# Gelu of the feed-forward as one ScalarE function instead of square, tanh and two VectorE products

**Profile.** How to read it: one execution, slowest core, us unless ns; L and a number is a source line. 1 busy time by engine, 2 the same in 40 slices (tenths; PEclk the granted TensorE clock), 3 DMA queues, 4 the chain that set the end, 5 groups by cost and what they waited for, 6 DMA issues and landing times. The chain is left out here.

```text
span 2411.6 us, 32185 instructions
## 1 busy us (share of the span) xinstructions
PE 1845.6 (77%) x10634; PEld 1443.9 (60%) x10634; DVE 2000.4 (83%) x5084; ACT 868.0 (36%) x1992; POOL 1351.2 (56%) x1208
## 2 busy tenths in 40 slices
PE   2455444469898989778874799999986589989996
PEld 2333233247777777665543677777764377777774
DVE  6999999669888888639974999999973599999992
ACT  4564555213232333223330243434342023323322
POOL 5433344177777777212226877777720687787760
PEclk9666666679999999989986999999998799999998
DMA  7443342174444444022316555545510655555540
GB/s 261 155 147 137 120 158 100 41 226 141 134 128 131 131 125 137 27 73 92 104 44 206 146 146 148 150 145 147 146 55 30 192 157 147 152 155 148 153 118 9
DMA packets 99671, 311.34 MB, mean 129 GB/s; under 512 B 16993, under 2 KB 27552, under 8 KB 96160
## 3 DMA queue, kind: packets, MB, share of 16 engines
q0 software_dynamic: 62400, 204.52, 29.6%
q1 hardware_dynamic: 33552, 101.16, 11.9%
q10 hardware_dynamic: 3536, 3.41, 0.4%
HBM read 274.10 MB, written 34.93 MB: 128 GB/s over the span
## 5 line engine op out<-in xcount | busy, mean ns | idle before, releaser
L955 POOL DMA_INDIRECT gathered_edges<-kv_rows,edge_source_row x780 | 856.5, 1098 | 252.9 <-issue 189.0
L1023 PE MATMUL ps_a<-gathered_edges,edge_to_node 128*128 128x264 f32 x1560 | 449.0, 413 | 151.2 <-DVE attention_pair L1197 96.5
L1023 PEld LDWEIGHTS ps_a<-gathered_edges,edge_to_node 128*128 128x128 f32 x1560 | 283.0, 202 | 203.5 <-issue 99.8
L1013 PE MATMUL ps_q<-query_parts,node_to_edge 128*128 128x256 bf16 x2340 | 336.0, 283 | 59.6 <-POOL query_parts L965 53.6
L1173 DVE TENSOR_TENSOR gathered_edges<-gathered_edges 128x512 f32<-128x512 f32 x390 | 329.2, 844 | 49.7 <-ACT gathered_edges L1115 49.6
L1069 PE MATMUL ps_o<-w_and_w,ff_hidden 128*128 128x256 f32 x1248 | 320.2, 405 | 19.6 <-DVE ff_hidden L1226 11.4
L1013 PEld LDWEIGHTS ps_q<-query_parts,node_to_edge 128*128 128x128 fp8e4 x2340 | 237.6, 102 | 138.8 <-POOL query_parts L965 54.8
L1165 DVE TENSOR_TENSOR query_times_key<-gathered_edges,ps_q 128x512 f32<-128x512 f32 x390 | 264.0, 677 | 65.0 <-PE ps_q L1013 55.9
L1057 PE MATMUL ps_w<-ff_input_transposed,w_and_w 128*128 128x256 f32 x1248 | 301.7, 386 | 3.8 <-ACT ff_input_transposed L294 3.8
L1069 PEld LDWEIGHTS ps_o<-w_and_w,ff_hidden 128*128 128x128 f32 x1248 | 253.6, 205 | 66.5 <-DVE ff_hidden L1226 15.7
L1057 PEld LDWEIGHTS ps_w<-ff_input_transposed,w_and_w 128*128 128x128 f32 x1248 | 238.1, 194 | 44.3 <-ACT ff_input_transposed L294 5.6
(11 more groups left out here) (162 smaller groups left out, 2896.8 us busy)
## 6 DMA issues: line engine op xcount, KB each, us to landing
adj_rows<-adj_in SPq DMA_DIRECT2D x26, 1664.0 KB, 7.0
kv_rows<-kv_to_store SPq DMA_DIRECT2D x78, 256.0 KB, 2.0
gathered_edges<-kv_rows,edge_source_row POOLq DMA_INDIRECT x780, 3.7
adj_transposed_in<-adj_transposed SPq DMA_DIRECT2D x26, 416.0 KB, 3.3
w_and_w<-L_w SPq DMA_DIRECT2D x6, 1024.0 KB, 10.5
adj_transposed<-adj_transposed_tile SPq DMA_DIRECT2D x13, 416.0 KB, 5.0
adj_transposed<-x_plus_bias SPq DMA_DIRECT2D x13, 416.0 KB, 4.5
x_nodes<-x_in ACTq DMA_DIRECT2D x13, 256.0 KB, 7.5
```

What stands on the lines that cost most here:

```text
L955: pool.indirect_dma_start(ring[:, k % RING, 0:2 * D], None, kv_d[table], bass.IndirectOffsetOnAxis(ap=src_row[:, k:k + 1], axis=0)).then_i ...
L1013: last = pe.matmul(ps_q[:, bank, i * D:(i + 1) * D], sel[:, t, k * P:(k + 1) * P], qs[:, t % 2, j, :], start=(j == 0), stop=(j == 2))
L1023: last = pe.matmul(ps_a[:, 0:D + HEADS], selT[:, k % 4, :], ring[:, k % RING, D:ROW], start=(k % EDGE_TILES == 0), stop=(k % EDGE_TILES == ...
```

**Starting point.**

| | us |
|---|---|
| time, median of 3 (lowest to highest) | 2414.95 (2411.35 to 2415.78) |
| the profiled execution's own time | 2413.33 |
| its span in the trace | 2411.6 |
| VectorE (DVE) busy | 2000.4 (83%) |
| TensorE (PE) busy | 1845.6 (77%) |
| GpSimd (POOL) busy | 1351.2 (56%) |
| ScalarE (ACT) busy | 868.0 (36%) |

**Task.**

```python
# layers 0, 2, 3
qkv = layer_norm(x, g1, be1) @ w_qkv                 # 8 heads of 32
attn = softmax(where(adj != 0, q @ k.T * SCALE, -inf))
x = x + (attn @ v) @ w_proj + b_proj
h2 = layer_norm(x, g2, be2)
ff = jax.nn.gelu(h2 @ w1 + b1) @ w2 + b2             # 256 -> 1024 -> 256, gelu in its tanh form
x = x + ff
```

**Change tried.** For each 256 columns of the hidden layer ScalarE read the PSUM tile twice, as Identity (h) and as Square, both with the bias. VectorE then made (h^2 + 1/0.044715) h for half of the hidden layer at a time, ScalarE took the tanh, VectorE made (1 + tanh) h, and the missing factor 0.5 was applied in the residual. Now ScalarE reads the PSUM tile once with the function `Gelu_apprx_tanh`, and VectorE has no part in it. The stages `inner` and `outer` are gone, the down projection follows sooner, and the residual is a plain addition.

```diff
-                first_down, lag = (12, 16) if with_qkv else (10, 15)
+                first_down, lag = (11, 15) if with_qkv else (9, 13)
...
-                stages = [(0, "att_turn"), (1, "project"), (2, "norm"), (5, "turn"), (6, "up_0"), (7, "up_1"), (8, "inner_0"), (8, "up_2"),
-                          (9, "outer_0"), (9, "up_3"), (10, "inner_1"), (11, "outer_1"), (first_down, "down_0"), (lag - 3, "down_1"),
+                stages = [(0, "att_turn"), (1, "project"), (2, "norm"), (5, "turn"), (6, "up_0"), (7, "up_1"), (8, "up_2"), (9, "up_3"),
+                          (first_down, "down_0"), (lag - 3, "down_1"),
                           (lag - 2, "down_2"), (lag - 1, "down_3"), (lag, "residual")] + [(lag + o, s) for o, s in after]
...
# TensorE, stages down_0 to down_3
-                            pe.wait_ge(*dve_gelu_out.at(2 * g + half))
+                            if i == 0:
+                                pe.wait_ge(*act_up_out.at(4 * g + 2 * half + 1))
...
# ScalarE, stages up_0 to up_3
-                                    act.wait_ge(*dve_gelu_out.at(2 * (g - 1) + half))
...
-                                    act.activation(ffh[:, f, :], src, ACT.Identity, bias=cols[:, cb1 + f:cb1 + f + 1])
-                                    last = act.activation(ffu[:, f, :], src, ACT.Square, bias=cols[:, cb1 + f:cb1 + f + 1])
+                                    last = act.activation(ffh[:, f, :], src, ACT.Gelu_apprx_tanh, bias=cols[:, cb1 + f:cb1 + f + 1])
...
-                            if stage in ("inner_0", "inner_1"):
-                                half = int(stage[-1])
-                                uu = ffu[:, 4 * half:4 * half + 4, :]
-                                act.wait_ge(*dve_gelu_in.at(2 * g + half))
-                                act.activation(uu, uu, ACT.Tanh, scale=GELU_SCALE * GELU_CUBE).then_inc(*act_tanh.up(2 * g + half))
...
# VectorE
-                            dve.scalar_tensor_tensor(out=uu, in0=uu, scalar=1.0 / GELU_CUBE, in1=hh, op0=ALU.add, op1=ALU.mult
-                                                     ).then_inc(*dve_gelu_in.up(2 * g + half))
...
-                            dve.scalar_tensor_tensor(out=hh, in0=uu, scalar=1.0, in1=hh, op0=ALU.add, op1=ALU.mult
-                                                     ).then_inc(*dve_gelu_out.up(2 * g + half))
...
-                            dve.scalar_tensor_tensor(out=pair_x(g), in0=ps_o[:, 1, :].rearrange("p (i n) -> p i n", i=2), scalar=0.5,
-                                                     in1=xb[:, g % 2], op0=ALU.mult, op1=ALU.add).then_inc(*dve_residual_2.up(g))
+                            dve.tensor_tensor(pair_x(g), ps_o[:, 1, :].rearrange("p (i n) -> p i n", i=2), xb[:, g % 2], ALU.add
+                                              ).then_inc(*dve_residual_2.up(g))
```

More of the change, by code:

```diff
@@ L25 @@
 RSQRT_MAGIC = float(0x5F3759DF)
-GELU_CUBE = 0.044715
-GELU_SCALE = 0.7978845608028654
 SEGMENT = 256
@@ L177, in graph_layers @@
         dve_residual_2 = signal("dve_residual_2")
-        dve_gelu_in = signal("dve_gelu_argument")
-        dve_gelu_out = signal("dve_gelu_product")
         dve_norms = signal("dve_squared_norms")
@@ L191, in graph_layers @@
         act_up_out = signal("act_ff_up_out")
-        act_tanh = signal("act_tanh")
         act_sq = signal("act_qk_squares")
```

**Forecast.** VectorE and TensorE were taken as close to full, TensorE's 32.9 us of a 36 us pair bounding the gain. 2415 - 39 + 69 + 38 = 2483 us, with semaphore steps 2490 us; range 2370 to 2720 us.

**Effect.** New time over old: 1.0144, so slower.

| | before | after |
|---|---|---|
| time, median (lowest to highest), us | 2413.15 (2409.26 to 2415.78) | 2448.53 (2443.26 to 2450.34) |
| span of the profiled execution, us | 2411.6 | 2446.0 |

The changed kernel is slower, clear of the noise but by less than 2%: ratio 1.0144, 95% interval 1.0122 to 1.0167, or 35 us. The time before is the median of four runs now, one more than ahead of the change.

What follows compares the result with a forecast made beforehand.

Steps and rivals of the forecast that it cites:

- Work taken from VectorE: Transformer layers: four VectorE instructions leave each pair; TensorE bounds the win at 3.1 us, a third counted: -39 us.
- Bunching: Down projection's matmuls move up into fewer steps beside projection and up stages, so only 1.0 us a pair is won.
- Table loads: Up steps: if gelu isn't in the Exp's table, two 1.28 us loads a step; +69 us, middle layer +38 us.
- 7 us for semaphores: Semaphore steps that a full ScalarE no longer hides raise the sum from 2483 to 2490 us.
- 0.44 us x 4 stages x 39 pairs: Four up steps a pair take 3.72 us of ScalarE against 3.28 us between steps before: +69 us.
- The 38 us for the middle layer's query and key work: Middle layer: three up steps a pair also hold about 2.9 us of ScalarE query, key and value work: +38 us.
- The upper part of the range: Loads costing more than 1.28 us, because ScalarE must first run empty, stretch the range upward, to 2720 us.
- The strongest rival: Gelu shares the Exp's table, nothing loads, two thirds of TensorE's bound return: 2337 us; this or hidden loads, chance 0.17.

**Why the prediction was right in direction and wrong in size.**

**Main cause.** The change became slower because, together with the gelu, the down projection and the residual were moved one to two steps sooner. With the gelu and all its table loads, but these stages at their offsets of before, the kernel took 2338 us against 2449 us. By the ratios to the kernel before, this move costs 107 us, and 107 us again in a kernel without table loads. The gelu itself gains: that kernel is 3.0% faster than the kernel before. In the last layer TensorE's granted clock was 1.00 with the offsets of before and in the kernel after (2010 to 2200 us), and the move still cost 34 us there. In the first and middle layers, 44 and 37 us, the clock also fell from 1.00 to 0.97; how much of their cost is the clock's wasn't measured.

**Work taken from VectorE (predicted -39 us): two large terms in one, and the net too large.** The prediction saw that TensorE's 32.9 us of a pair of 36 us bound the gain at 3.1 us, and took two thirds off, 82 us in all, since the down stages bunch. Without table loads and with the offsets of before the kernel took 2289 us, 122 us below by the ratio, or 3.1 us for each of the 39 pairs. That this meets the bound is in part luck: from the first to the last pair the three layers gained 50, 17 and 39 us, the usual pair of the last layer took 36.8 and not 36 us before, and the granted clock rose from 0.92 to 0.98 in the first layer (600 to 940 us) and from 0.96 to 1.00 in the last (2010 to 2200 us). The move took 107 us back. Net of both, the kernel after without loads won 15 us (2394 us against 2410 us for the kernel before beside it), where the prediction had 39.

**Bunching (82 of the 107 us, and only in part by the mechanism named).** The prediction spoke of too full steps. Moving one down stage into the full step of the next pair's projection changed nothing (2337 against 2338 us). Full steps in a row did go with a wait: in the kernel after three down stages stand in succession up to the projection, and in the last layer VectorE's first residual addition waits 1.8 us a pair for it. With the third of them moved out of that step the wait was gone and the pair took 36.7 instead of 37.8 us, though this also filled a light step. Emptied steps cost as well. In the first and last layer the two steps in which VectorE works on the norm were left without a down stage, none coming soon behind the gelu: 2363 us, 24 us more than with the offsets of before. The residual also came two steps sooner in that kernel. With those steps filled and the first two down stages soon behind the gelu it took 2345 us, 7 us more. A sooner residual alone was seen to cost 22 us in the middle layer, where it fell into the step of its own last down stage. In the last layer emptied steps and soon stages cost 0.6 us a pair each and both 2.6 us. How the 107 us divide over these places stays open.

**Table loads (predicted +69 and +38 us, with 7 us for semaphores): right mechanism, twice too dear; this is the step that failed.** The gelu didn't share the Exp's table: 267 loads of 1.28 us came in, and a gelu step of ScalarE takes 3.68 us, 3.72 predicted. The Trainium skill, page ScalarE: Activation LUTs, section "Table sets", has Exp and the plain gelu in different sets, as the prediction says, and calls gelu_apprx_tanh, the function used here, separate from the plain one without naming its set; that it isn't loaded with the Exp is shown by the 267 loads alone. The loads cost 50 us (55 us by the plain medians), not 114. The failed step is the product 0.44 us x 4 stages x 39 pairs: it took every overrun of ScalarE as lost. With loads in the last two up stages of a pair only, the kernel took 2406 us against 2394 us without any; in the first and last layer these loads cost nothing. Besides, an Exp stood between the gelus in 132 stages, not in 156. The 38 us for the middle layer's query and key work were wrong as well: that layer lost 11 us to the loads against 22 and 24 us in the others, and 15 us against 9 and 21 us with the offsets of before. The upper part of the range counted on loads dearer than 1.28 us; their mean was 1283 ns.

**The sum.** Along the kernels measured, the change is -122 us for the work taken away, +107 us for the move and +50 us for the loads, +35 us. These terms must add up, since each is the difference of two measured kernels; the agreement proves nothing more. In the prediction's own terms the relief less the bunching was -15 us, not -39, and the loads were +50 us, not +114. The loads were 64 us too high and the gain 24 us too high. These two errors have opposite sign and left +75 in place of +35 us: the right side, inside the range, at twice the size.

**The strongest rival** (the gelu shares the table, 2337 us) didn't happen: the loads are there. With the offsets of before the kernel reached 2338 us with all of them; that the two numbers meet is chance.

**Where it shows in the trace.** From the first to the last pair the three layers grew by 3.8, 35.2 and 16.0 us. Outside of these stretches the span shrank by some 20 us, mostly behind the first and the last layer's last pair (11 us each). With the gelu and the offsets of before it already shrank by 7 us at both, so some 4 us at each come from the sooner stages.

**What to carry to other kernels.**

When a change frees one engine and also moves stages of another, price the two apart: here they were -122 and +107 us. In a software pipeline look not only for steps that get too full but for steps left empty of the engine that bounds the kernel, above all beside the other engine's long chains. Here one full step was evened out by its neighbours; three in a row, and a run of light ones, went with waits. In this kernel the switch of ScalarE's table between two alternating functions cost two loads a turn, but what it cost the kernel depended on the step that it fell into.

**What the runs showed of the hardware.**

In this kernel the load stands behind the wait of the function that it serves. In the kernel after the 135 loads for the gelu had 68.0 us of idle time before them, 66.2 us of it ended by the matmul whose result the gelu reads, so this idle time wasn't used for loading.

TensorE's granted clock in the first layer differed between kernels that do the same matmuls. Windows view of 600 to 940 us, first the kernel before, then the one with gelu and the offsets of before:

```profile
600.00:940.00 340.00, 303.49 (x1607) 252.49 (x1606) 294.18 (x628) 111.45 (x299) 256.45 (x285) 0.92 0.45 129
```

```profile
600.00:940.00 340.00, 312.59 (x1768) 261.72 (x1767) 279.46 (x661) 177.91 (x317) 257.73 (x316) 1.00 0.50 143
```

The second was granted the full clock and took 0.177 us of TensorE for a matmul against 0.189 us (busy time by count). The kernel after had 0.97 in this window against 0.92 before, which probably kept the growth of its first layer at 3.8 us. In the middle layer it was the other way round, and that layer grew by 35.2 us (1400 to 1720 us, first the kernel before, then the kernel after):

```profile
1400.00:1720.00 320.00, 307.80 (x1611) 246.11 (x1610) 311.43 (x733) 134.02 (x367) 228.28 (x210) 1.00 0.51 147
```

```profile
1400.00:1720.00 320.00, 290.86 (x1465) 230.74 (x1465) 247.30 (x643) 157.30 (x310) 179.39 (x191) 0.97 0.46 132
```

What the clock did to the times wasn't isolated. Without loads and with the offsets of before it was 0.98 in the first window at the densest work of all; what sets it wasn't tested.
